# New unit order on all engines, a moved attention-division buffer, other banks for the first MLP, and spread weight loads

### Which function is being tuned?

```python
h = _L0_tok_ref(x, ...)                      # 16x16 patch convolution plus positions
h = jnp.concatenate([h, txt], axis=1)        # (32, 64 + 77, 192)
h = h + _L0_attn_ref(_layernorm(h), ...)
h = h + _L0_ffn_ref(_layernorm(h), ...)
...
# _L0_attn_ref: selective scan, 384 channels x 16 states, then a gated FFN
z = h @ W_in.T
z = z * jax.nn.sigmoid(h @ W_gate.T)
y = selective_scan(z, W_xproj, W_dt, b_dt, A_log, D_skip)
x = residual + y @ W_out.T
hf = rmsnorm(x, w_ffn_norm)
ffn = jax.nn.silu(hf @ W_gate_ffn.T) * (hf @ W_up.T) @ W_down.T
...
# _L0_ffn_ref: 12-head attention, an MLP, then 4 experts with top-2 gates (all 4 computed)
x = x + ctx @ out_w.T + out_b
x = x + jax.nn.gelu(x @ mlp_w1 + mlp_b1, approximate=False) @ mlp_w2 + mlp_b2
for e in range(NEXP):
    he = jax.nn.gelu(xm @ exp_w1[e] + exp_b1[e], approximate=False)
    oe = he @ exp_w2[e] + exp_b2[e]
    moe_out = moe_out + comb[..., e:e + 1] * oe
```

### What was edited?

The orders of all four engines are replaced by others. The buffers `cs` and `inverse` move from the memory of the scans to `gf`, which holds the FFN's gate-up product. A's MLP and its transpose (`m1`, `m2`, `tr` with k = 3) take banks 4 to 7 in place of 0 to 3. The attention and MLP weights, and the first two experts, are loaded behind other, later steps of the scans. The sums `h0w` and `h1x` on GpSimd become units of their own, and ScalarE and VectorE get waits for the readers of buffers that both groups use.

```diff
-BEHIND = {3: ("attn", ["place", "split"]), 4: ("attn", ["wqk"]), 5: ("attn", ["wv", "pick", "mb2"]), 6: ("attn", ["wo"]),
-          7: ("mlp", ["mw1"]), 9: ("mlp", ["mw2"]), 10: ("mlp", ["gw", "eb2", "earlier"])}
+BEHIND = {3: ("attn", ["place", "split"]), 5: ("attn", ["wqk"]), 7: ("attn", ["wv", "pick", "mb2"]), 9: ("attn", ["wo"]),
+          S + 1: ("mlp", ["mw1"]), S + 3: ("mlp", ["mw2"]), S + 4: ("mlp", ["gw", "eb2", "earlier"])}
...
-        ring = kind in ("sum_s", "m1", "m2", "gate", "cbt", "b2", "e1", "eo") or (kind == "tr" and k >= 3)
+        ring = kind in ("sum_s", "gate", "cbt", "b2", "e1", "eo") or (kind == "tr" and k == 4)
+        ring = ring or (g == G - 1 and (kind in ("m1", "m2") or (kind == "tr" and k == 3)))
...
     PE_: in_order(
-        "A.conv B.conv A.tr A.z*3 B.tr A.xp A.dt*3 B.z*2 A.sum_s B.z A.sum_s*3 B.xp A.sum_s*3 B.dt*3 A.sum_s*9 "
-        "A.wout*3 B.sum_s*2 A.tr B.sum_s A.gu*2 B.sum_s A.gu*2 B.sum_s*2 A.dn*3 B.sum_s*3 A.tr A.qp*3 A.v A.qk "
-        "B.sum_s A.qk*5 B.sum_s A.qk*4 B.sum_s A.qk*2 A.v*2 A.S A.v B.sum_s A.S*2 B.sum_s A.S*5 A.mt A.pl B.sum_s "
-        "A.mt A.S2*2 B.sum_s A.S2*2 A.pl B.wout*3 A.ctx A.S2*4 B.tr A.sum B.gu*4 A.ctx B.dn A.sum B.dn*2 A.ow*3 "
-        "A.tr B.tr A.m1 B.qp*3 B.v B.qk*2 A.m1 B.qk*4 A.m1 B.qk*5 A.m1 B.qk B.v*2 B.S B.v A.m1 B.S*2 A.m1 B.S "
-        "A.m2 B.S*2 A.m2 B.S*2 A.m2 B.mt B.pl B.S2*2 A.tr B.S2*2 A.gate B.mt A.e1*3 A.cbt A.e1*2 A.b2*3 A.e1 "
-        "B.ctx A.e1*2 B.sum A.e1*4 B.pl A.eo B.S2*2 A.eo*2 B.S2*2 A.e1*4 B.ctx A.e1*2 B.sum A.eo*2 B.ow*3 A.eo "
-        "B.tr A.e1*2 B.m1*6 A.e1*2 B.m2*3 A.e1*2 A.eo*3 B.tr A.eo B.gate A.eo B.e1*6 B.cbt A.eo B.b2*3 B.e1*6 "
-        "B.eo*3 B.e1*6 B.eo*3 B.e1*6 B.eo*6"),
+        "A.conv B.conv A.tr A.z*3 B.tr A.xp A.dt*3 B.z*3 B.xp A.sum_s B.dt*3 A.sum_s*15 A.wout*3 B.sum_s*3 A.tr "
+        "A.gu*2 B.sum_s A.gu*2 B.sum_s*2 A.dn*3 B.sum_s*3 A.tr A.v*4 A.qp*3 B.sum_s*2 A.qk*7 B.sum_s A.qk*5 "
+        "B.sum_s A.S*2 B.sum_s A.S B.sum_s A.S*2 B.sum_s A.mt A.S A.pl A.S A.S2*4 A.S A.ctx A.mt B.wout A.sum "
+        "A.pl B.wout*2 A.S2*4 A.ctx B.tr A.sum B.gu A.ow*3 B.gu*3 A.tr B.dn*3 A.m1*5 B.tr A.m1 B.qp A.m2 B.qk*4 "
+        "A.m2*2 B.qp*2 B.v*2 B.qk*8 A.tr B.v*2 B.S*4 A.gate B.S A.e1*5 B.mt A.e1 B.pl A.cbt B.S A.e1 B.S2*2 "
+        "A.b2*3 A.e1 B.S2 A.e1 B.S2 B.S A.e1 B.S A.e1 B.ctx B.mt A.e1 B.pl B.sum A.eo B.S2 A.eo B.S2*2 A.eo B.S2 "
+        "A.e1*4 B.ctx A.e1*2 B.sum A.eo*2 B.ow*3 A.eo B.tr A.e1*2 B.m1*6 A.e1 B.m2*3 A.e1*3 A.eo*2 B.tr A.eo*2 "
+        "B.gate B.e1*2 A.eo B.e1*3 A.eo B.cbt B.e1 B.b2*3 B.e1*6 B.eo*4 B.e1*6 B.eo*2 B.e1*6 B.eo*6"),
...
     DVE_: in_order(
-        "A.conv A.norm A.scale B.conv A.x1 B.norm B.x1 B.scale A.z*3 A.dt*3 A.dtend A.bx A.rec A.bx B.z A.rec "
-        "A.bx B.z A.rec A.bx B.z A.rec A.bx A.rec A.bx A.rec A.bx A.rec A.bx A.rec A.bx A.rec A.bx A.rec A.bx "
-        "A.rec A.bx A.rec A.bx A.rec A.bx A.rec A.bx A.rec B.dtend A.bx A.rec B.bx B.rec B.bx B.rec A.y B.bx "
-        "A.wout*3 B.rec A.norm B.bx B.rec A.scale B.bx B.rec B.bx A.gu B.rec B.bx A.gu*2 B.rec B.bx A.gu A.dn "
-        "B.rec B.bx A.dn*2 B.rec B.bx A.norm A.x3 A.scale B.rec B.bx B.rec B.bx A.qp*3 B.rec B.bx B.rec B.bx "
-        "B.rec B.bx A.S B.rec B.bx A.S*7 B.rec A.pl B.y A.w1 A.pl B.wout A.w1 B.wout*2 B.norm B.scale A.sum "
-        "B.gu*4 B.dn A.sum B.dn*2 B.norm A.ow*3 B.scale B.x3 B.qp*3 B.S*4 A.m2 B.S*2 A.m2 B.S*2 A.m2 A.norm B.pl "
-        "A.scale A.xs A.gate A.top A.cbt A.b2*3 B.sum B.pl A.w1 A.eo*3 A.w1 B.sum A.eo*2 B.ow*3 A.eo B.m2*3 "
-        "B.norm A.eo B.scale A.eo*2 B.xs A.eo B.gate B.w2 A.eo B.top B.gl*3 B.cbt B.gl*3 A.eo B.b2*3 B.w2 B.gl*4 "
-        "B.eo B.w1 B.eo B.gl*2 B.eo B.gl*3 B.w1 B.eo B.gl B.eo B.gl*2 B.eo B.w2 B.gl*5 B.eo B.gl B.w2 B.eo*5"),
+        "A.conv A.norm A.scale B.conv A.x1 B.norm B.x1 B.scale A.z*3 A.dt*3 A.dtend A.bx B.z A.rec A.bx B.z*2 "
+        "A.rec A.bx A.rec A.bx A.rec A.bx A.rec A.bx A.rec A.bx A.rec A.bx B.dtend A.rec A.bx A.rec A.bx A.rec "
+        "A.bx A.rec A.bx A.rec A.bx A.rec A.bx A.rec A.bx A.rec A.bx A.rec B.bx B.rec B.bx B.rec A.y B.bx A.wout "
+        "B.rec A.wout B.bx A.wout A.norm B.rec A.scale B.bx B.rec B.bx B.rec A.gu*2 B.bx B.rec A.gu B.bx A.gu "
+        "B.rec A.dn B.bx A.dn B.rec A.dn B.bx A.norm B.rec A.scale B.bx A.x3 B.rec B.bx B.rec B.bx B.rec B.bx "
+        "A.qp*3 B.rec B.bx B.rec B.bx B.rec A.S*5 B.y A.S A.pl A.S A.w1*2 A.S B.wout A.sum A.pl B.wout*2 B.norm "
+        "B.scale A.sum B.gu A.ow*3 B.gu*3 B.dn*3 B.norm B.scale B.x3 B.qp A.m2*3 A.norm B.qp*2 A.scale B.S*3 A.xs "
+        "A.gate B.S*2 A.top B.pl B.S A.cbt A.b2*3 B.S*2 A.w1 B.pl B.sum A.eo*3 A.w1 B.sum A.eo*2 B.ow*3 A.eo "
+        "B.m2*3 B.norm B.scale A.eo*3 B.xs A.eo B.w2 B.gate A.eo B.gl*2 B.top B.gl A.eo B.cbt B.gl*2 B.b2 B.gl "
+        "B.b2*2 B.w2 B.gl*5 B.eo B.gl B.eo B.w1 B.eo*2 B.w1 B.gl*5 B.eo B.gl B.eo B.w2 B.gl*5 B.eo B.gl B.eo B.w2 "
+        "B.eo*4"),
...
     POOL_: in_order(
-        "A.norm B.norm A.acc A.hc*16 B.hc*2 A.norm B.hc*7 A.norm B.hc*7 B.norm*2 A.x5 A.norm B.x5 B.norm")}
+        "A.norm B.norm A.acc A.hc*16 B.hc*3 A.norm A.h0w B.hc*6 A.norm B.hc*7 B.norm B.h0w A.x5 B.norm A.norm "
+        "A.h1x B.x5 B.norm B.h1x")}
...
+        cs, inverse = (cut(gf[:, :, :].rearrange("p a n -> p (a n)"), MC * L * i, MC, L) for i in range(2))
...
-                 ("combT", 1, (N,), F32), ("cs", 1, (MC, L), F32), ("gr", 1, (2, NT, NEXP * NEXP), F32)]
-        later, places, o = {}, {}, aligned(scans_at)
...
-        inverse = at(places["second_hi"], "inverse", 128, MC, L, dtype=F32)
...
-                        first_layer(0, 0)
-                    elif j == S - 2:
-                        second_layer(0, 0)
-                    elif j == S + NBC:
-                        first_layer(1, 1)
-                    elif j == S + NBC + 1:
-                        second_layer(1, 1)
+                    elif j in (S + 5, S + 8):
+                        first_layer((j - S - 5) // 3, (j - S - 5) // 3)
+                    elif j in (S + 7, S + 10):
+                        second_layer((j - S - 7) // 3, (j - S - 7) // 3)
...
                 elif kind == "gu":
+                    if g and k == 0:
+                        act.wait_ge(s_wd.sem, s_wd.at(g - 1))
+                        act.wait_ge(s_ctx.sem, s_ctx.at(g - 1))
...
                 elif kind == "sum":
+                    if g and k == 0:
+                        dve.wait_ge(s_ow.sem, s_ow.at(g - 1))
...
-                    if k == 1:
-                        for t, (t0, rows) in enumerate(TILES):
-                            Q.tensor_tensor(h0[g][0:rows, t, :], h0n[g][0:rows, t, :], xa[g][0:rows, t, :], ALU.add
-                                            ).then_inc(s_h0w.sem, 1)
-                    elif k == 3:
-                        for t, (t0, rows) in enumerate(TILES):
-                            Q.tensor_tensor(acc2[g][0:rows, t, :], h0[g][0:rows, t, :], hn[g][0:rows, t, :], ALU.add
-                                            ).then_inc(s_h1x.sem, 1)
+                elif kind == "h0w":
+
+                    pool.wait_ge(e_wo.sem, e_wo.at(g))
+                    for t, (t0, rows) in enumerate(TILES):
+                        Q.tensor_tensor(h0[g][0:rows, t, :], h0n[g][0:rows, t, :], xa[g][0:rows, t, :], ALU.add
+                                        ).then_inc(s_h0w.sem, 1)
+                elif kind == "h1x":
+
+                    pool.wait_ge(e_m2.sem, e_m2.at(g))
+                    for t, (t0, rows) in enumerate(TILES):
+                        Q.tensor_tensor(acc2[g][0:rows, t, :], h0[g][0:rows, t, :], hn[g][0:rows, t, :], ALU.add
+                                        ).then_inc(s_h1x.sem, 1)
```

More of the change, by code:

```diff
@@ L152 @@
     PE_: in_order(
-        "A.conv B.conv A.tr A.z*3 B.tr A.xp A.dt*3 B.z*2 A.sum_s B.z A.sum_s*3 B.xp A.sum_s*3 B.dt*3 A.sum_s*9 "
-        "A.wout*3 B.sum_s*2 A.tr B.sum_s A.gu*2 B.sum_s A.gu*2 B.sum_s*2 A.dn*3 B.sum_s*3 A.tr A.qp*3 A.v A.qk "
-        "B.sum_s A.qk*5 B.sum_s A.qk*4 B.sum_s A.qk*2 A.v*2 A.S A.v B.sum_s A.S*2 B.sum_s A.S*5 A.mt A.pl B.sum_s "
-        "A.mt A.S2*2 B.sum_s A.S2*2 A.pl B.wout*3 A.ctx A.S2*4 B.tr A.sum B.gu*4 A.ctx B.dn A.sum B.dn*2 A.ow*3 "
[5 rows of a table removed]
-    ACT_: in_order(
-        "A.tr A.z*3 B.tr A.xp A.dt*3 A.dtend A.dec*2 B.z*2 A.dec*2 B.z A.dec B.acc A.dec B.acc A.dec B.acc B.xp "
-        "A.dec*2 B.dt A.dec B.dt A.dec B.dt A.dec*3 B.dtend A.dec*2 A.setup*2 B.dec*6 A.tr B.dec A.gu B.dec A.gu "
[5 rows of a table removed]
@@ new lines @@
+        "A.gu*2 B.sum_s A.gu*2 B.sum_s*2 A.dn*3 B.sum_s*3 A.tr A.v*4 A.qp*3 B.sum_s*2 A.qk*7 B.sum_s A.qk*5 "
+        "B.sum_s A.S*2 B.sum_s A.S B.sum_s A.S*2 B.sum_s A.mt A.S A.pl A.S A.S2*4 A.S A.ctx A.mt B.wout A.sum "
[5 rows of a table added]
+    ACT_: in_order(
+        "A.tr A.z*3 B.tr A.xp A.dt*3 A.dtend A.setup B.z A.dec B.acc B.z A.dec B.z A.dec B.acc B.xp B.acc A.dec*3 "
```

(37 more changed lines are left out.)

### What did one profiled run look like?

The page is one execution under the profiler, slowest core; times in us unless marked ns, Lnnn a source line. Parts: engine busy times, 40 slices in busy tenths (PEclk is TensorE's granted clock), DMA queues, the critical chain, the costliest instruction groups (busy, mean ns, idle before and its releaser), DMA issues.

```text
span 372.8 us, 4856 instructions; the slowest of 8 cores (365.9 to 372.8 us)
## 1 busy us (share of the span) xinstructions
PE 303.3 (81%) x1758; PEld 221.5 (59%) x1758; DVE 231.6 (62%) x410; ACT 168.3 (45%) x345; POOL 82.8 (22%) x71
## 2 busy tenths in 40 slices
PE   3796468673684995895987989986999999999997
PEld 2664234221252662553564856665888888879996
DVE  1635979779969578999467382385362502487571
ACT  1128473795412421570235107517587051486760
POOL 0150335543527325351102020002000101100000
PEclk9989588879685899898569999995899999999999
DMA  7925688885371323230000000000042020022230
GB/s 193 244 83 63 140 170 166 146 159 167 66 198 46 62 62 62 33 63 0 2 0 3 0 0 2 0 2 0 15 157 65 0 63 3 0 78 94 65 88 24
DMA packets 15652, 25.94 MB, mean 70 GB/s; under 512 B 1864, under 2 KB 12276, under 8 KB 15628
## 3 DMA queue, kind: packets, MB, share of 16 engines
q1 hardware_dynamic: 15628, 25.63, 29.6%
HBM read 25.12 MB, written 0.51 MB: 69 GB/s over the span
## 4 chain that ended last, share of the span: by engine, by line
PE 57%; DVE 21%; ACT 7%; DMA 6%; issue 5%; POOL 3%; SPq 0%; DVEq 0%; ACTq 0%; POOLq 0%
PE P L539 14%; DVE ring L1139 7%; PE P L544 6%; PE P L545 5%; PE P L606 5%; DMA bc<-state_rows 4%; DVE P L1130 4%; DVE mf L1186 2%; PE P L743 2%; PE P L767 2%; PE P L768 2%; PE P L766 2%; POOL ring L1268 2%; PE P L691 2%; DMA pT<-in_patches 2%
## 5 line engine op out<-in xcount | busy, mean ns | idle before, releaser
L606 PE MATMUL P<-ring,ident 128*128 128x462 f32 (+1 forms) x128 | 64.2, 634 | 30.0 <-POOL ring L1268 30.0
L1268 POOL TENSOR_TENSOR ring<-ring,bc 128x846 f32<-128x846 f32 x32 | 58.5, 1828 | 84.6 <-DVE P L1130 77.2
L1139 DVE TENSOR_TENSOR_SCAN ring<-abar,P 128x852 f32<-128x852 f32 x32 | 61.6, 1925 | 0.7
L606 PEld LDWEIGHTS P<-ring,ident 128*128 128x128 f32 x128 | 25.7, 218 | 56.9 <-POOL ring L1268 42.5
L776 ACT ACTIVATE abar<-dt,negA 128x282 f32<-128x282 f32 x96 | 43.2, 522 | 26.7 <-DVE ring L1139 23.0
L1130 DVE TENSOR_TENSOR P<-zu,bc 128x846 f32<-128x846 f32 x32 | 33.5, 1048 | 7.1 <-DMA bc<-state_rows 4.7
L776 ACT ACTIVATE ge<-P,vec 128x282 f32<-128x282 f32 x48 | 24.2, 510 | 20.1 <-PE P L747 20.0
L1247 POOL TENSOR_TENSOR sm<-sm,half 128x6 f32<-128x6 f32 (+1 forms) x8 | 9.5, 1189 | 105.9 <-DVE sm L949 46.0
L539 PE MATMUL P<-ew,ge 128*128 128x192 f32 (+1 forms) x144 | 25.3, 329 | 0.1
L539 PEld LDWEIGHTS P<-ew,ge 128*128 128x128 f32 (+1 forms) x144 | 20.3, 161 | 3.6 <-issue 1.0
L1186 DVE TENSOR_REDUCE mf<-P 71x6 f32<-71x846 f32 (+1 forms) x16 | 15.8, 1029 | 9.6 <-PE P L655 9.6
(11 more groups left out here) (191 smaller groups left out, 624.1 us busy)
## 6 DMA issues: line engine op xcount, KB each, us to landing
bc<-state_rows SPq DMA_DIRECT2D x32, 282.0 KB, 5.4
ew<-in_ew SPq DMA_DIRECT2D x6, 768.0 KB, 4.8
ew<-in_ew SPq DMA_DIRECT2D x6, 576.0 KB, 4.0
w_mw<-in_mw SPq DMA_DIRECT2D x1, 768.0 KB
pT<-in_cw SPq DMA_DIRECT2D x2, 288.0 KB, 3.7
w_mw<-in_mw SPq DMA_DIRECT2D x1, 576.0 KB
w_wgf<-in_wgf SPq DMA_DIRECT2D x1, 512.0 KB, 7.5
w_wup<-in_wup SPq DMA_DIRECT2D x1, 512.0 KB, 8.1
```

The source lines that it names most:

```text
L606: last = mm(P[:, bank + i, 0:MD * GB * (cols.stop - cols.start)], ident[:, :], h[:, :, cols], start=(k == 0), stop=(k == S - 1))
L1139: T.tensor_tensor_scan(ring[:, j % NRING, :], abar[:, j % NABAR, :], bx_in_psum(), 0.0, ALU.mult, ALU.add).then_inc(s_h.sem, 1)
L1268: Q.tensor_tensor(v, v, b_or_c(j, 1), ALU.mult).then_inc(s_hc.sem, 1)
```

### How fast was the old version?

| | before |
|---|---|
| median of 3 runs (lowest to highest) | 381.4 us (373.36 to 382.82) |
| profiled execution: its own time | 374.57 us |
| its span, slowest core (all cores) | 372.8 us (365.9 to 372.8) |
| TensorE busy | 303.3 us (81%) |
| VectorE busy | 231.6 us (62%) |
| ScalarE busy | 168.3 us (45%) |
| GpSimd busy | 82.8 us (22%) |
| mean granted TensorE clock, 8 cores | 0.894 to 0.921 |

### What was expected?

Until about 177 us nearly full VectorE was taken to bound the kernel, then TensorE in the last 43 us. From 374.6 us, minus 3, minus 6, plus 2 gave 367.6 us; predicted 368 us, between 359 and 380.

### Did it help?

New time over old: 0.968, so faster.

| | before | after |
|---|---|---|
| median of the runs (lowest to highest) | 377.58 us, 4 runs (373.36 to 382.82) | 361.41 us, 4 runs (360.2 to 363.17) |
| ratio, after to before | | 0.968, 95% interval 0.961 to 0.975 |
| profiled execution: its own time | 374.57 us | 361.05 us |
| its span, slowest core (all cores) | 372.8 us (365.9 to 372.8) | 359.3 us (355.6 to 359.3) |
| mean granted TensorE clock, 8 cores | 0.894 to 0.921 | 0.919 to 0.933 |

What follows compares the result with a forecast made beforehand.

Steps and rivals of the forecast that it cites:

- The loads: First scan's second half: loads spread over more steps remove products' waits for state rows, two longest 1.37 and 1.79 us; 3 us off.
- The order: Second scan's stretches: the new unit order fills 6 of the 16.3 us that TensorE idles; 6 us off.
- nearly full: Second scan until about 177 us: VectorE busy 19.85 of 21 us at its end, so TensorE's remaining idle time stays.
- The carriers that were named: First group: score maxima behind the last recurrence, division outside scan memory, MLP not awaiting scan banks; together fill 6 us.
- The division's price: Shared gate-up buffer: second group's tanh waits for first group's second division, one gate-up unit covering on TensorE; 2 us added.
- The rival: Gate-up buffer hand-over and scan: fixed orders stall each other, fill no idle time, add 7 us: 382 us; slower 0.17.

### Why was the prediction right, and which terms were not?

The prediction forecast 368 us, between 359 and 380, and faster; the kernel takes 361.4 us, 12 us less than the 374.2 us of the kernel before, where 7 us had been forecast. The sum was: 3 us off for the loads, 6 us off for TensorE's idle time filled by the order, 2 us on for the division. The direction and the loads were foreseen. That the time lies in the range is in part luck: the largest part of the gain came from waits of VectorE that the sum didn't price, and the price that it did set did not come. The runs, with the slowest core, which is the metric, and the middle one of the eight (the median of their spans), which varies less: in the changed kernel's runs it lies within 1.2 us, the slowest within 3.0.

| kernel | slowest core, us | middle core, us |
|---|---|---|
| before | 374.2 | 370.3 |
| changed | 361.4 | 357.9 |
| changed, with the old places of the loads | 364.6 | 360.0 |
| changed, with the old loads, buffers and banks | 365.2 | 359.4 |
| changed, with the old order up to the gate-up products (one run) | 366.2 | 362.5 |
| before, with the new order up to the gate-up products | 365.6 | 362.4 |
| before, with the new order from the scan's output projection to the gate-up products | 365.7 | 361.8 |
| before, with the new order from the attention's norm to the gate | 380.4 | 377.5 |

**The main cause is one stretch of VectorE's order**, between the end of the first scan and the first group's gate-up products. With only that stretch in the new order, and the other orders, loads, buffers and banks as before, the kernel took 365.7 us: 7.6 us less by the ratio, of 12. In the kernel before VectorE took the output projection's three tiles in a row, waiting 1.51, 1.18 and 0.73 us for them, and the first gate-up product after 3.51 us of waiting for its tanh: 6.93 us together, and 3.9 to 6.9 us on the eight cores. All the while a step of the second scan's recurrence, 1.9 us of work with its product and its decays ready, stood behind them in the list. The new order puts one recurrence between two tiles and one ahead of the gate-up product. In that kernel 1.51 us of the 6.93 us of waiting are left (0.5 to 1.5 us on the eight cores), and the norm's scaling, which no longer runs beside a long GpSimd product, takes 1.18 us in place of 2.84. These 5.4 and 1.7 us add to 7.1 us, beside the 7.6 that were measured at the end; no run takes the two apart. TensorE starts its first gate-up product 7.7 us earlier (112.5 against 120.2 us, medians of the cores).

**The loads: right in mechanism, and about right in size.** Forecast was 3 us, from two waits of the first scan's products for their state rows, of 1.37 and 1.79 us. With the old places of the loads put back into the changed kernel it took 364.6 us, 3.1 us more, though the two intervals overlap; the middle core took 2.1 us more, and the median of the cores' waits for state rows was 2.9 us against 0.9. So the spread loads bring 2 to 3 us. The core that waits longest isn't always the slowest one: with the loads, buffers and banks all put back, the slowest core waited 0.8 us and another one 4.9 us.

**The order: right in sign, but its larger carrier was missed.** The prediction saw that TensorE idles for 16.3 us in three stretches of the second scan, counted on 6 us, and left the rest aside because VectorE was called nearly full. That step failed. The figure given for it, 19.85 of 21 us, held for the scan's end; in the stretch with the first norm VectorE was busy for 12.68 of 16.00 us, in a row that lay beside it. An engine that waits in its own list, with ready work behind the wait, is not full. The carriers that were named (the first group's score maxima behind the last recurrence, the division's new place and the MLP's new banks) count, but come second. With the order new up to the gate-up products, the new orders behind them brought the slowest core from 365.6 to 365.2 us and the middle core from 362.4 to 359.4 us, 3 us; of the new place and banks no effect shows (364.6 against 365.2 us), and the score maxima were not tested by themselves. They count for more where the earlier order is old: the changed kernel with the old order up to the gate-up products took 366.2 us, 8 us less than the kernel before, with the loads' 2 to 3 us among them. So the order up to the gate-up products is worth 8.6 us without the other parts and 4.8 us beside them: the gains overlap, and can't be added up.

**The division's price: not there.** 2 us were forecast because the second group's tanh must wait for the first group's second division, with one gate-up unit on TensorE to cover it. Buffers and banks put back, beside old loads, changed 364.6 to 365.2 us, which shows no cost. The one gate-up unit takes 3.8 us in the trace, from 193.46 to 197.24 us, and the division 3.5 us, so the one covers the other. The unit takes that long because the granted clock was 0.55 from 193.4 to 197.3 us, that is for the most part the lower of its two levels, 1.2 GHz: a pair of the unit's products took 0.94 us, against 0.48 us from 113.1 to 116.0 us, where the granted clock was 1.00. By an estimate from these two figures, four pairs at 0.48 us would have left some 1.8 us idle, about the price that was forecast; no run shows it.

**The rival, 382 us by orders that stall against each other,** did not come in the changed kernel, but it is no phantom. The kernel before with only the new order from the attention's norm to the gate took 380.4 us: it started the gate 5.9 us earlier, and then needed 16.8 us to the first expert unit, against 3.2 us before, because the joint of the two orders put what was left of the second group's scores and maxima in between.

**The clock.** From the output projection to the end of the second gate-up unit TensorE has the same 53 products in the kernel before (first row) and with the norm stretch alone in the new order (second row). Columns: stretch, us, TensorE's busy time, its weight loads, VectorE, ScalarE, GpSimd, granted clock, DMA share, GB/s.

```profile
102.70:126.30 23.60, 17.30 (x53) 11.76 (x54) 16.24 (x24) 5.22 (x14) 10.54 (x8) 0.71 0.49 121
101.60:120.10 18.50, 16.32 (x53) 11.07 (x54) 16.53 (x25) 5.76 (x14) 9.86 (x8) 0.82 0.65 139
```

Of the 5.1 us between them 4.1 us are idle time that is gone, and 1.0 us is busy time, for the same products at a granted clock of 0.82 in place of 0.71: a filled wait pays a little more than itself here. In the kernel before, TensorE had stood idle for 6.25 us up to 117.03 us; the clock was at its lower level, 0.50, while it worked through the next 5.7 us, and mostly at the higher one behind them:

```profile
117.00:122.70 5.70, 5.67 (x13) 3.37 (x14) 4.16 (x5) 2.14 (x5) 3.09 (x2) 0.50 0.39 86
122.70:126.20 3.50, 3.50 (x15) 2.75 (x14) 1.35 (x3) 1.66 (x4) 0.58 (x1) 0.92 0.54 110
```

The Trainium skill, TensorE: Matmul & The Clock Gate, Part 1, says that the throttled state is the default and that activity releases it; the trace agrees, by these two rows.

### What carries over to other kernels?

In a kernel whose engines take their work in fixed lists, don't read an engine's share of busy time to see if it is full: look at each of its waits for what stands next in the list and was already runnable. Where a recurrence with its own rhythm shares an engine with another stage, try that stage's units singly between its steps, rather than several that wait for the same producer in a row. An order that wins in its own stretch can lose more at the joint with the next one. Gains of several such places overlap, so measure each of them alone and each of them left out.

### What was not expected of the hardware?

The three scalings of the norm took 2.84 us before and 1.18 us after, with the same operands. On the eight cores it was 2.84 or 2.85 us before, and 1.17 or 1.18 us after. The instructions one by one, kernel before: the first scaling lasts from 114.39 us for 2394 ns, to 116.78, while the two behind it take 309 and 301 ns; GpSimd's product of the scan, 1811 ns, runs from 114.85 to 116.66 us. So the scaling ends 0.12 us behind GpSimd's product. The timeline's rows of the two engines:

```profile
114.39 2.84 DVE L965 TENSOR_SCALAR hn<-xa,sm 128x192 f32<-128x192 f32 x3
114.85 1.81 POOL L1268 TENSOR_TENSOR ring<-ring,bc 128x846 f32<-128x846 f32 x1
```

In the changed kernel the scalings lie ahead of GpSimd's next product, which starts at 112.24 us, and are done by 111.14. The Trainium skill, SBUF — State Buffer, section Who interferes with whom, says that a tensor_scalar of VectorE in a mode that uses two ports and a GpSimd instruction exclude each other for the whole instruction; the trace agrees, with 2394 ns for a scaling of some 300, though no row names the mode. Shorter instructions of GpSimd cost less here: with the norm stretch alone in the new order, the scalings beside GpSimd's additions of 586 to 597 ns took 391 and 642 ns. Some 1.7 us of the 7.6 us that this stretch's new order is worth lie in this, and no run here takes it apart from the waits.
